# Cross projections in full precision, cross normalisation on GpSimd, and a new order of work on all engines

## What was changed

- Cross projections: the normalised input and the context are no longer split; they are turned and multiplied in float32 with the float32 weights (two transposes for four, two products for six), and the factor W_SCALE goes out of what follows. The two split pieces leave GpSimd, the split of the cross weights leaves VectorE.
- `normalize_cross` moves from VectorE to GpSimd.
- The first pair's statistics come ahead of the angles on VectorE.
- The clears of the keys and of the cross tiles move from ahead of the first step into GpSimd's steps 1 to 3; loads are handed out between the queues of SyncE and ScalarE in another order, the first load of x has two pairs for four, and the context is loaded earlier.
- Each engine's step begins elsewhere in the cycle, so that lags are smaller by one for what now stands behind the cut; some pieces also change places: on TensorE the cross `turn_slots` stands ahead of the self `scores`, the self `turn_slots` behind `scoresT_first` and `turn_max`, `gate_up` ahead of the cross `mix`; on ScalarE `self_values` stands behind the cross `take_stacked`; on VectorE `ffn_residual` stands ahead of the statistics; on GpSimd all are laid out anew.

```diff
-X_FIRST, X_SECOND = 4, 9
+X_FIRST, X_SECOND = 2, 9
...
-            s.inputsT = sb(f"{n}_inputsT", [128, 2 if s.causal else 4, TOK], F16)
+            s.inputsT = sb(f"{n}_inputsT", [128, 2, TOK], F16 if s.causal else F32)
...
         def _(sp):
-            sp.dma_start(c_float[:], a["c_float"]).then_inc(first_loaded, 16)
             sp.dma_start(x_chunk(0, X_FIRST), x_d[:, 0:X_FIRST, :]).then_inc(x_first_loaded, 16)
...
             sp.dma_start(ident[:], a["c_eye"]).then_inc(self_loaded, 16)
+            sp.wait_ge(self_loaded, 64)
+            sp.dma_start(pick[:].rearrange("p n m -> p (n m)"), a["c_pick"]).then_inc(pick_loaded, 16)
             sp.dma_start(x_chunk(X_FIRST, X_SECOND), x_d[:, X_FIRST:X_SECOND, :]).then_inc(x_second_loaded, 16)
+            sp.dma_start(w_both[:, 4 * D:], a["w_both"][:, 4 * D:]).then_inc(late_loaded, 16)
+            sp.dma_start(biases[:], a["biases"].partition_broadcast(128)).then_inc(late_loaded, 16)
+            sp.dma_start(value_bias[:], a["value_bias"]).then_inc(late_loaded, 16)
+            sp.dma_start(w_int[:], a["w_int"]).then_inc(late_loaded, 16)
...
-                load_context(at(2))
-                spread_keys(B, at(4))
-                spread_keys(A, at(1))
-                store(at(8))
+                spread_keys(B, at(3))
+                load_context(at(0))
+                spread_keys(A, at(0))
+                store(at(6))
...
             pool.memset(A.slots[:], 0.0).then_inc(self_slots_cleared, 1)
-            pool.memset(A.values[:], 0.0)
-            pool.memset(A.key_diag[:], 0.0).then_inc(self_cleared, 1)
-            pool.wait_ge(self_cleared, 1)
+            pool.memset(A.values[:], 0.0).then_inc(self_values_cleared, 1)
+            pool.wait_ge(self_values_cleared, 1)
+
+            def clear_self_keys():
+                pool.memset(A.key_diag[:], 0.0).then_inc(self_cleared, 1)
 
...
                 pool.memset(B.shift[:], 0.0)
-                pool.memset(B.values[:], 0.0)
+                pool.memset(B.values[:], 0.0).then_inc(cross_slots_cleared, 1)
+                pool.wait_ge(cross_slots_cleared, 1)
+
+            def clear_cross_keys():
                 pool.memset(B.key_diag[:], 0.0).then_inc(cross_cleared, 1)
-                pool.wait_ge(cross_cleared, 1)
-
-            clear_cross()
...
             @for_live_pairs
+            def normalize_cross(p):
+                if p.first >= 1:
+                    pool.wait_ge(B.inputs_turned, index(p))
+                t = later(p, LAG_CROSS)
+                pool.wait_ge(rstd_ready, index(t, 1))
+                pool.tensor_scalar(normed[1][:], x_of(p), moments[:, t.u, 1, 0:1], rstd[:, t.u, 1:2], ALU.subtract, ALU.mult).then_inc(normed_ready[1], 1)
+
+            @for_live_pairs
             def normalize_ffn(p):
...
             @for_live_pairs
-            def split_cross(p):
-                pool.wait_ge(normed_ready[1], index(p, 1))
-                split_input(2, normed[1][:], B.inputs_turned, p)
-
-            @for_live_pairs
-            def split_context(p):
-                pool.wait_ge(context_loaded[p.u], half_count(p, 16))
-                split_input(3, context[:, p.u, :], B.inputs_turned, p)
-
-            @for_live_pairs
             def add_out_bias(p):
...
-                normalize_ffn(at(7))
-                split_self(at(1))
-                add_out_bias(at(5))
-                split_context(at(3))
-                split_max(B, at(5))
-                hidden_low(at(8))
-                split_ffn(at(7))
-                cross_low(at(4))
-                add_rotation(at(1))
+                split_low(at(1))
...
-                split_low(at(1))
...
-                split_cross(at(3))
-
-            run(step, {5: lambda: pool.wait_ge(out_bias_ready, 1)})
+                normalize_cross(at(3))
+                split_self(at(0))
+                normalize_ffn(at(6))
+                split_ffn(at(6))
+                split_max(B, at(4))
+                hidden_low(at(7))
+                add_out_bias(at(4))
+                cross_low(at(3))
+                add_rotation(at(0))
+
+            run(step, {1: clear_self_keys, 2: clear_cross, 3: clear_cross_keys, 4: lambda: pool.wait_ge(out_bias_ready, 1)})
...
+            act.dma_start(c_float[:], a["c_float"]).then_inc(first_loaded, 16)
...
-            act.dma_start(pick[:].rearrange("p n m -> p (n m)"), a["c_pick"]).then_inc(pick_loaded, 16)
-            act.dma_start(w_both[:, 4 * D:], a["w_both"][:, 4 * D:]).then_inc(late_loaded, 16)
-            act.dma_start(w_int[:], a["w_int"]).then_inc(late_loaded, 16)
-            act.dma_start(biases[:], a["biases"].partition_broadcast(128)).then_inc(late_loaded, 16)
-            act.dma_start(value_bias[:], a["value_bias"]).then_inc(late_loaded, 16)
...
 
-                self_values(at(1))
                 self_high(at(1))
...
                 take_stacked(B, at(4))
+                self_values(at(1))
                 ffn_tanh(at(7))
...
 
-            dve.memset(stats[:], 1.0)
+            done(dve.memset(stats[:], 1.0))
+            all_moments(pair_at(0))
             dve.wait_ge(act_setup, 1)
...
             dve.tensor_scalar(reduced[:], reduced[:], 3.1415925, -3.1415925, ALU.min, ALU.max).then_inc(angles_ready, 1)
-            all_moments(pair_at(0))
-
             done(dve.tensor_tensor(decay[:], inv_xi[:], gate[:, 2, :], ALU.mult))
...
                 normalize(0, 0, p)
-
-            @for_live_pairs
-            def normalize_cross(p):
-                if p.first >= 1:
-                    dve.wait_ge(B.inputs_turned, index(p))
-                normalize(1, LAG_CROSS, p)
...
-                add_residual(B, at(6))
-                ffn_hidden(at(8))
-                maximum(B, at(5))
-                add_qk_bias(at(4))
-                invert(A, at(3))
-                scale_mixed(A, at(3))
-                rotate(at(1))
-                add_residual(A, at(3))
...
-                ffn_residual(at(8))
...
-                normalize_cross(at(3))
...
-
-            run(step, {2: spread_value_bias, 3: add_up_out_bias, 4: late_setup})
+                add_residual(B, at(5))
+                ffn_hidden(at(7))
+                maximum(B, at(4))
+                add_qk_bias(at(3))
+                invert(A, at(2))
+                scale_mixed(A, at(2))
+                rotate(at(0))
+                add_residual(A, at(2))
+                ffn_residual(at(7))
+
+            run(step, {1: spread_value_bias, 2: add_up_out_bias, 3: late_setup})
...
             def turn_cross(p):
-                pe.wait_ge(split_done[2], index(p, 1))
-                pe.wait_ge(split_done[3], index(p, 1))
+                pe.wait_ge(normed_ready[1], index(p, 1))
+                pe.wait_ge(context_loaded[p.u], half_count(p, 16))
                 if p.first >= 1:
                     pe.wait_ge(B.stacked_ready, index(p))
-                turn_parts(B.lin[:, 0:TOK], split[2])
-                turn_parts(B.lin[:, TOK:2 * TOK], split[3]).then_inc(B.inputs_turned, 1)
+                pe.transpose(B.lin[:, 0:TOK], normed[1][:], ident[:])
+                pe.transpose(B.lin[:, TOK:2 * TOK], context[:, p.u, :], ident[:]).then_inc(B.inputs_turned, 1)
...
                 pe.wait_ge(B.inputsT_ready, index(p, 1))
-                for n, columns in ((0, slice(0, D)), (2, slice(D, 3 * D))):
-                    for m, (part, weights) in enumerate(((0, 0), (0, 1), (1, 0))):
-                        last = mm(B.lin[:, columns], B.inputsT[:, n + part], w_cross16[:, weights, columns], n == 0 and m == 0)
-                last.then_inc(B.qkv_ready, 1)
+                mm(B.lin[:, 0:D], B.inputsT[:, 0], w_cross[:, 0:D], True)
+                mm(B.lin[:, D:3 * D], B.inputsT[:, 1], w_cross[:, D:3 * D], False).then_inc(B.qkv_ready, 1)
...
-                pe.wait_ge(cross_weights_split, 1)
...
-                scoresT_first(B, at(5))
-                self_qkv(at(1))
-                scoresT_rest(B, at(5))
-                project(A, w_self_out, at(3))
-                down(at(8))
...
+                turn_ffn(at(7))
...
-                turn_slots(B, at(4))
-                turn_ffn(at(7))
...
+                gate_up(at(7))
...
-                gate_up(at(7))
+                scoresT_first(A, at(2))
+                turn_max(A, at(2))
...
-                turn_max(A, at(2))
-                scoresT_first(A, at(2))
+                project(B, w_cross_out, at(5))
...
-                project(B, w_cross_out, at(5))
...
+                scoresT_first(B, at(4))
+                self_qkv(at(0))
+                scoresT_rest(B, at(4))
+                project(A, w_self_out, at(2))
+                down(at(7))
+                turn_slots(B, at(3))
...
```

More of the change, by code:

```diff
@@ L111, in build @@
         w_self16 = sb("w_self16", [128, 2, 3 * D], F16)
-        w_cross16 = sb("w_cross16", [128, 2, 3 * D], F16)
         w_int = sb("w_int", [128, 3, HIDDEN], I32)
@@ L151, in build @@
         weights_split = sem("weights_split")
```

(20 more changed lines are left out.)

## What the kernel has to compute

```python
x = x + attn(layernorm(x))             # 16 heads of 8, rotated q and k, causal, decaying with distance
x = x + xattn(layernorm(x), ctx, ctx)  # 16 heads of 8, biases on q, k, v and the output
x = x + ffn(layernorm(x))              # silu(x @ Wg.T) * (x @ Wu.T) @ Wd.T, hidden 384

def xattn(q, k, v):
    qh = split_heads(q @ W_q.T + b_q); kh = split_heads(k @ W_k.T + b_k); vh = split_heads(v @ W_v.T + b_v)
    weight = softmax(einsum('bhqd,bhkd->bhqk', qh, kh) / sqrt(8))
    return merge_heads(einsum('bhqk,bhkd->bhqd', weight, vh)) @ W_o.T + b_o
```

## Baseline

| | before |
| --- | --- |
| median of 3 runs, us | 745.25 (743.9 to 747.01) |
| profiled execution, us; span of its core | 742.7; 740.9 |
| granted TensorE clock, mean | 0.979 |
| busy: TensorE, weight load | 646.7 us (87%), 543.0 us (73%) |
| busy: VectorE, ScalarE, GpSimd | 605.1 us (82%), 580.5 us (78%), 554.8 us (75%) |
| chain of waits: TensorE, ScalarE, DMA, issue, queue of SyncE | 47%, 14%, 12%, 10%, 7% |

### Profiler output for the unedited kernel

How to read it: one execution, slowest core, us unless ns; L and a number is a source line. 1 busy time by engine, 2 the same in 40 slices (tenths; PEclk the granted TensorE clock), 3 DMA queues, 4 the chain that set the end, 5 groups by cost and what they waited for, 6 DMA issues and landing times.

```text
span 740.9 us, 44470 instructions
## 1 busy us (share of the span) xinstructions
PE 646.7 (87%) x18626; PEld 543.0 (73%) x18626; DVE 605.1 (82%) x1526; ACT 580.5 (78%) x1350; POOL 554.8 (75%) x1177
## 2 busy tenths in 40 slices
PE   0469899999989999999999999989989999999863
PEld 0247788788777787778787888878777888878652
DVE  6367788889888888889898989889888899888751
ACT  1358788888878888888888888888888888888641
POOL 7355778778777877787887888777778888787643
PEclk9989999999999999999999999999999999999985
DMA  6252222222222222222222222222222222222110
GB/s 193 61 123 39 35 38 42 44 46 38 40 41 44 39 41 42 44 40 42 40 45 38 45 42 43 46 35 44 39 47 36 44 42 45 43 42 42 30 25 12
DMA packets 167768, 34.39 MB, mean 46 GB/s; under 512 B 142096, under 2 KB 167056, under 8 KB 167568
## 3 DMA queue, kind: packets, MB, share of 16 engines
q1 hardware_dynamic: 166560, 29.80, 22.1%
q10 hardware_dynamic: 1008, 1.75, 0.7%
HBM read 10.53 MB, written 4.19 MB: 20 GB/s over the span
## 4 chain that ended last, share of the span: by engine, by line
PE 47%; ACT 14%; DMA 12%; issue 10%; SPq 7%; DVE 5%; POOL 4%; ACTq 1%; DVEq 0%; POOLq 0%
PE psum L820 39%; DMA cross_key_diag<-cross_stacked 12%; SPq L325 7%; PE psum L876 5%; PE psum L826 4%; ACT cross_stacked L558 3%; ACT self_values L515 3%; DVE x_all L772 2%; ACT cross_values L515 1%; ACT self_slots L503 1%; ACT ffn_inputT L497 1%; ACT cross_slots L503 1%; POOL rstd L375 1%; POOL self_slots L397 1%; POOL ffn_hidden L448 0%
## 5 line engine op out<-in xcount | busy, mean ns | idle before, releaser
L754 DVE TENSOR_REDUCE cross_neg_max<-psum 128x16 f32<-128x1024 f32 x64 | 78.4, 1225 | 27.4 <-PE psum L820 27.4
L550 ACT ACTIVATE cross_probs<-psum 128x1024 f32<-128x1024 f32 x64 | 65.6, 1024 | 23.3 <-PE psum L820 22.4
L754 DVE TENSOR_REDUCE self_neg_max<-psum 128x16 f32<-128x1024 f32 x64 | 77.7, 1215 | 0.3 <-issue 0.2
L820 PE MATMUL psum<-cross_stacked,cross_key_diag 128*128 128x64 f16 x1024 | 51.0, 194 | 21.8 <-DMA cross_key_diag<-cross_stacked 21.7
L550 ACT ACTIVATE self_probs<-psum 128x1024 f32<-128x1024 f32 x64 | 65.6, 1025 | 3.9 <-PE psum L820 3.8
L448 POOL TENSOR_TENSOR ffn_hidden<-ffn_hidden 128x384 f16<-128x384 f32 x64 | 58.5, 914 | 12.8 <-ACT ffn_hidden L574 12.7
L385 POOL TENSOR_TENSOR rot<-rot_a,rot_b 128x256 f32<-128x256 f32 x64 | 46.6, 728 | 28.3 <-DVE rot_b L736 27.7
L820 PEld LDWEIGHTS psum<-cross_stacked,cross_key_diag 128*128 128x128 f16 x1024 | 42.5, 98 | 33.6 <-issue 23.9
L558 ACT ACTIVATE self_stacked<-psum 128x1024 f16<-128x1024 f16 x64 | 64.3, 1005 | 2.2 <-PE psum L876 2.1
L375 POOL TENSOR_TENSOR rstd<-var_eps,minus_half 128x3 f32<-128x3 f32 x70 | 61.7, 881 | 5.5
L759 DVE RECIPROCAL self_inv_sum<-psum 128x128 f32<-128x128 f32 x64 | 60.7, 949 | 6.0 <-PE psum L820 6.0
(11 more groups left out here) (134 smaller groups left out, 2152.2 us busy)
## 6 DMA issues: line engine op xcount, KB each, us to landing
self_key_diag<-self_stacked SPq DMA_DIRECT2D x256, 32.0 KB, 2.4
cross_key_diag<-cross_stacked SPq DMA_DIRECT2D x256, 32.0 KB, 2.0
context<-in_ctx SPq DMA_DIRECT2D x64, 64.0 KB, 2.0
out_x<-x_all SPq DMA_DIRECT2D x64, 64.0 KB, 1.8
x_all<-in_x SPq DMA_DIRECT2D x3, 896.0 KB, 5.7
x_all<-in_x SPq DMA_DIRECT2D x1, 832.0 KB, 11.4
w_int<-in_w_int ACTq DMA_DIRECT2D x1, 576.0 KB, 7.8
pick<-in_c_pick ACTq DMA_DIRECT2D x1, 512.0 KB, 6.4
```

Source lines behind the costliest of these rows:

```text
L550: act.activation(s.probs[:].rearrange("p (b n) -> p b n", b=2), s.scores, ACT.Exp, scale=SCORE_SCALE).then_inc(s.probs_ready, 1)
L754: dve.tensor_reduce(s.neg_max[:], s.scores.rearrange("p b (h k) -> p (b h) k", k=SEQ), AX.X, ALU.max, negate=True).then_inc(s.max_ready, 1)
L820: return pe.matmul(o, lhsT, rhs, start=start, stop=True, skip_group_check=True)
```

## Expected

TensorE was taken to bound the steady part, where 21 us added and 20 us returned come out about even; the start gives 5 us net and shorter queues perhaps a few more, so 737 us, range 718 to 756.

## Timing with the edit

The kernel now needs 2.4% less time.

The kernel after takes 727.0 us (median, 725.35 to 729.74) against 745.33 us of the kernel before: 0.976 of it, 95% interval 0.9724 to 0.9796. That is 18.3 us less, where 8.3 were forecast.

A forecast was written before the change was run, and what follows sets the result against it.

The forecast's parts named there:

- Steady part "about even": Steady pairs: 21 us added on TensorE over 64 pairs, 20 us returned if the cross key transfer's wait goes.
- the price of the full-precision transposes: TensorE, cross part: two full-precision transposes for four half-precision ones add 0.17 us a pair.
- two bounds: TensorE: two full-precision transposes take between 0.22 us, as the four half-precision ones, and 0.56 us.
- The key wait given back: TensorE's wait for the cross key transfer goes as that transfer starts earlier: 0.32 us a pair, 20 us.
- The other engines have slack: VectorE, ScalarE and GpSimd: work taken from them is not itself a gain, as TensorE bounds the steady part.
- shorter queues: Engines other than TensorE: a few us more may be saved, beyond the start's 5 us net.
- Start: VectorE's angles no longer held behind GpSimd's clears: 8 us saved, 5 net, about half the moved clears in the path.
- The other side: Full-precision transposes cost 0.28 us each, key wait becomes another: 32 us added, about 760 us; slower given 0.28.

## Review

### Why the predicted gain was too small, and where the prediction was wrong

- **The main cause.** A pair (the step from one self maximum on VectorE to the next) takes as long as the longest loop of waits through the fixed orders of the engines, and the change brings those loops, in most pairs, below what TensorE's own work needs. Before, the regular pair, the length that occurs most often and that TensorE fills nearly without a wait, took 9.97 us, but the mean was 10.43, mainly as TensorE waited 23.3 us in all for the cross key transfer, the DMA that spreads the stacked cross keys; after, 0.6 us of that wait is left, the regular pair takes 10.04 us and the mean is 10.15. Over the 56 pairs from the eighth to the last that is 16.1 us less; the start took 2.5 back and the end gave 2.1, which makes the 15.6 us by which the span fell.
- **No part does it alone.** With full precision alone the kernel took 742.6 us (ratio 1.0005); with the new steady orders of GpSimd, ScalarE, VectorE and TensorE alone 771.6 us, in a loop of 10.78 us a pair that holds the context's split and the cross normalisation; with the new kernel's normalisation put back on VectorE 760.4 us, at 10.57 us a pair; with its self-value copies put back to the front of ScalarE's step 763.6 us. The orders take out the key wait and need the freed work to avoid a new one. For the normalisation this is shown by putting it back; for the splits it is read from the loop of 10.78 us and from the 10.57 us without them, as the new orders were not run with the splits kept and the normalisation moved.
- **Steady part "about even": wrong, through one term, the price of the full-precision transposes.** The prediction set 20 us given back against 21 us added. It charged TensorE 0.33 us a pair: 0.16 for the projections in full precision and 0.17 for the transposes. The projections grew from 0.68 to 0.81 us, 0.13, nearly as said. The transposes were the mis-sized term: two of full precision fill 0.22 us, as the four of half precision did (with full precision alone they filled 0.25 us, and the product behind them 0.22 in place of 0.28). The middle was taken between two bounds, and the lower bound was the truth. The regular pair grew by 0.07 us (0.09 with precision alone), so 64 pairs cost some 5 us, not 21; 11 of the 16 us between are the transposes. TensorE's busy time did grow by 17.7 us, but it is no measure of that price: with the order round the cross slots alone, and all products as before, the regular pair already showed it busy for 10.10 us, against 9.77 before and 9.90 with precision alone. The Trainium skill ("TensorE: Matmul & The Clock Gate", section "Terms") says that the trn2 matmul has a transpose mode, four times faster for FP32; the trace agrees in direction, with 0.11 us for a 128-column transpose beside 0.28 for a full-precision product of that width.
- **The key wait given back, 0.32 us a pair or 20 us: the size was right, the reason too short.** The mean excess of a pair over the regular one fell by 0.35 us. But moving the cross slots forward is not enough for it: with that alone the key waits vanished and the kernel took 738.0 us, since the self slots then waited behind the power on GpSimd at 10.26 us a pair. With ScalarE's order alone it took 759.3 us, as the self slot transposes waited for the value copies.
- **"The other engines have slack, so the work taken from them is not itself a gain": half right.** Precision alone, which takes four split operations from GpSimd and shortens a copy on ScalarE, gained nothing; the few us more that the prediction hoped for from shorter queues on these engines did not show there either. Yet 0.8 us of context split on GpSimd and 0.35 us of normalisation on VectorE stood in the loop that the new orders ran into without the freed work. Mean busy shares of 75 to 82% told nothing of that.
- **Start, 8 us saved and 5 net, with about half of the moved clears in the path: wrong in sign.** TensorE did begin 7.3 us earlier, near the 8 that were said. But the clears in the first steps lay almost wholly in the path (9.1 of 10.0 us, set against the new kernel with the clears put back ahead of its first step): the self slots' low part started at 20.31 us behind a clear of 3.51 us, though ScalarE had its part ready at 17.56, and the weights' conversion on VectorE took 4.55 us beside the clear of the cross keys, against 0.65 before and 1.11 with the clears put back. The eighth pair came 2.5 us later than before. With the clears put back ahead it came 2.3 us earlier than in the new kernel (723.1 us against 727.0; the intervals overlap).
- **The other side**, full-precision transposes at 0.28 us each and a new wait, so 32 us added and about 760 us: did not happen, though new waits of that kind arose in four of the kernels that have only a part of the change (759 to 772 us). Its sum does not come out either: 32 us on 745 with little returned is nearer 775.
- **Some luck.** The two misses pulled in opposite ways: TensorE was charged some 16 us too much, and the start was put 7.5 us too well. With the start put right and all else as it stood, the forecast would have been some 745 us, next to no gain; most of the 10 us by which it was off is what the two leave of each other.

What stays open: which other place of the context's split, or of the normalisation on VectorE, would have let the orders alone work; only one was run. SyncE's order, the new order of loads and the earlier first statistics were not run by themselves. Nor was it tried why the key transfer took 3.2 to 4.0 us in some pairs where its median is 2.0.

### What to carry to other kernels

In a software pipeline of fixed engine orders, look for the loops: follow the chain of waits from one instruction to the same one a pair later, add up what stands in it, and compare that with the busiest engine's own pair. A reordering that clears the longest loop only gains down to the next one, so list what will stand in the next before pricing it, and read the busiest engine's floor from the pairs that run without a wait, not from the mean. Setup work moved off the start is not hidden where the first steps already wait for that same engine: here 9.1 of 10.0 us of clears came back.

### What the runs showed of the hardware

- A full-precision 128x128 transpose holds TensorE for 0.11 us, twice a half-precision one (0.055), while a full-precision 128-column product holds it for 0.28.
- An operation on VectorE can last as long as a clear on GpSimd beside it: in the kernel before, the angle operation took 3.50 us, against 0.23 in the kernel after, and ended at 13.68 us, the clear beside it at 13.59. The conversion of the weights took 4.55 us, against 0.65 before: it began at 40.74 us, 0.03 behind an addition on GpSimd, and ended 0.41 us behind the clear that followed that addition. Not every operation is held: the self maximum, which reads PSUM, took 1.19 us at 27.41 us, no longer than the 1.22 of later pairs, inside the 1.94 us clear of the cross slots from 27.09. The Trainium skill ("SBUF — State Buffer", section "SBUF: two separate sides") states that the port pair which the two engines share is an exclusive lock, held for a whole instruction by whichever starts first, an operation on GpSimd or one on VectorE in a two-port mode; the ends of the angle operation and of its clear agree.
